# A post-norm attention and expert layer: experts' full blocks placed among the last tile's routing, and the last stage's root and inversion placed on two other engines

## The chip, the cores and the metric

The kernel runs on one core of one Trainium2 chip. The metric is the device time of one execution in microseconds; the time before is the median of three runs. Engines: TensorE (PE, with its weight loads PEld), VectorE (DVE), ScalarE (ACT), GpSimd (POOL) and SyncE (SP), which here issues DMAs.

## What is computed

One layer on x of shape [1, 2048, 128], all in float32:

```
x = layernorm(x + attention(x))        # 16 heads of 8, rope, causal, softmax, output projection
x = layernorm(x + experts(x))          # 8 experts, hidden 352, top 2 of a softmax of gate scores plus a bias

# experts: tokens sorted by expert, each row scaled by its score
h = silu(xe @ w1[e]) * (xe @ w3[e])
out[token] += h @ w2[e]
layernorm(x) = (x - mean) / sqrt(var + 1e-5)
```

## The kernel before

**Attention.** Queries go in four tiles of 512 (`TILES`), each in four groups of four heads: 16 steps. A step walks the keys in blocks of 128, and one such block for four heads is a quad; there are 160 (`QUADS`), 96 before tile 3. In quad t TensorE multiplies scores (`scores`), ScalarE takes exponentials, and TensorE weighs the values (`weigh`). Beside them TensorE computes tasks of raw scores for later steps (`max_task`), and VectorE reduces each to its row maxima (`reduce_max`, line 903); three PSUM banks turn between the two. `pace` spreads the tasks over the quads, four or five a quad in the stretch spoken of here; the last is done in quad 138.

**The order.** Every engine is one hand-ordered program, and semaphores join them. `side_jobs` gives a table of jobs by quad, which each engine reads in its own loop. A tile's jobs come after its last step: heads, attnT, proj, stats, norm, normT, gate, score, pick0, pick1, rank, place0, place1, scale. They finish the attention (transposes, output projection, layer norm), compute the gate's scores, pick two experts for each token, rank the tokens within each expert with a triangular matmul, and give each token and choice a slot in a DRAM array sorted by expert (`routed_rows`). Scale multiplies the rows by their scores, in eight groups of 128, and GpSimd scatters each with an indirect DMA (line 612). Tiles 0 to 2 have these jobs in the quads of the next tile. Tile 3's stand in quads 160 to 182, where no attention is left.

**The table.** From the number of tokens of each expert VectorE then computes for each of 39 blocks (`NBLK`, the most there can be) its expert and its first row (lines 1029 to 1051, `blk_tab`). SyncE writes one pad of 128 rows behind each expert's rows (line 498).

**Experts.** Block j: SyncE reads the block's row from the table (line 506) and loads its 128 rows (line 511; four places, so block j waits until block j-4 is transposed and its destinations are kept). TensorE transposes them (`rows_T`, line 1300), ScalarE copies that (line 799), VectorE copies the expert's two first matrices (`copy_weights`, line 1059). TensorE multiplies the two hidden products (`hidden_T`, line 1305), ScalarE applies silu to the first (line 812), VectorE multiplies both (line 1071), TensorE multiplies back (`down`, line 1315), ScalarE copies the result (line 805) and GpSimd stores it by token with an indirect DMA (line 662), keeping the destinations of a later block (line 655). On TensorE the order in block j is: first product of j, transpose of j+1, second product of j, `down` of j-1.

**Last stage.** SyncE loads both results of each token, for four tiles. GpSimd adds x (line 669), VectorE sums, takes moments (lines 1078 to 922), GpSimd computes (var + eps) to the power -0.5 (line 581), VectorE the shift (line 1082), ScalarE normalizes four blocks a tile (line 822), SyncE stores.

## Time and profile before

| what | value |
|---|---|
| median of three runs | 655.88 us (653.36 to 659.4) |
| the profiled execution | 663.02 us |
| its span, and its granted TensorE clock | 661.2 us, 0.933 |
| busy, share of the span: PE, DVE, ACT, POOL | 85%, 73%, 57%, 25% |
| the chain that ended last: PE, DVE, issue, POOL | 45%, 19%, 16%, 9% |
| DMA | 30.77 MB, mean 47 GB/s |

Times in the profile count from the start of the span. A matmul's end is modelled, so neighbours on TensorE overlap. What stands in brackets is the engine's idle time just before the instruction, and who ended it. PEclk is the granted TensorE clock as a share of 2.4 GHz; 0.50 is 1.2 GHz.

### The profile page before, as it was taken

Reading aid. Unit: us, or ns where it says so; the run is one execution under the profiler, and the core shown is the slowest. Engines: PE = TensorE matmul, PEld = TensorE weight load, DVE = VectorE, ACT = ScalarE, POOL = GpSimd, SP = SyncE. Lnnn points to the kernel's source line nnn. Section 1 sums busy time; section 2 is a strip of 40 time slices with the busy share of each in tenths; the row PEclk is TensorE's granted clock in tenths of the full one; section 3 lists DMA queues with packets and bytes.
Section 4 is the critical chain, followed back from the end, with each engine's and each line's share of the span. In section 5 each row is a group of like instructions: output and inputs, shape, how many; then the busy total and the mean of one; then the engine's idle time right before and its main releaser. Section 6 shows DMA issues by size and latency. Waiting matters only on the chain.

```text
span 661.2 us, 23059 instructions
## 1 busy us (share of the span) xinstructions
PE 560.6 (85%) x9534; PEld 339.2 (51%) x9534; DVE 479.5 (73%) x1094; ACT 377.4 (57%) x852; POOL 163.8 (25%) x250
## 2 busy tenths in 40 slices
PE   5679889989889989999999998999999407999940
PEld 2336345645446545455565463463433307999940
DVE  6968778889959899979989888889600352555525
ACT  2234337666547666667777675677899122444413
POOL 5725005010340010250000000610000042555645
PEclk9969889999979999999999998999999756999975
DMA  6533004010120101030101000000000021222233
GB/s 166 167 99 96 21 13 135 13 54 21 36 86 7 49 3 53 3 87 3 53 3 54 3 3 2 28 12 2 2 3 2 1 62 49 67 65 68 56 115 100
DMA packets 35252, 30.77 MB, mean 47 GB/s; under 512 B 4371, under 2 KB 32989, under 8 KB 35149
## 3 DMA queue, kind: packets, MB, share of 16 engines
q1 hardware_dynamic: 30336, 22.86, 12.1%
q0 software_dynamic: 2272, 4.72, 2.1%
q10 hardware_dynamic: 2540, 1.72, 0.9%
q8 instruction: 76, 1.25, 0.8%
q14 instruction: 28, 0.22, 0.1%
HBM read 12.80 MB, written 6.85 MB: 30 GB/s over the span
## 4 chain that ended last, share of the span: by engine, by line
PE 45%; DVE 19%; issue 16%; POOL 9%; SPq 3%; ACT 3%; DMA 3%; another core or an unknown queue 0%; POOLq 0%; ACTq 0%; DVEq 0%
PE bank L1246 13%; DVE mpart L903 12%; PE scoresT L1222 11%; PE bank L1152 9%; POOL expert_rows L662 6%; PE scoresT L1152 5%; ACT probs L750 1%; DMA xres<-in_L_attn_x 1%; POOL probs L655 1%; PE scoresT L1227 1%; PE bank L1187 1%; PE bank L1157 1%; POOL routed_rows L612 1%; DVE stats L917 1%; PE bank L1179 1%
## 5 line engine op out<-in xcount | busy, mean ns | idle before, releaser
L750 ACT ACTIVATE probs<-scoresT 128x512 f32<-128x512 f32 (+3 forms) x640 | 296.9, 550 | 125.8 <-PE scoresT L1222 63.7
L903 DVE TENSOR_REDUCE mpart<-bank 128x1 f32<-128x512 f32 (+3 forms) x432 | 247.8, 604 | 30.9 <-PE bank L1157 14.6
L1222 PE MATMUL scoresT<-QA,KA 110*32 110x512 bf16 (+3 forms) x2560 | 241.5, 352 | 5.4 <-ACT probs L750 3.6
L1152 PE MATMUL bank<-KA,QA 107*32 107x512 bf16 (+3 forms) x1728 | 174.2, 359 | 16.7 <-DVE mpart L903 11.8
L1246 PE MATMUL bank<-probs,vaug 128*9 128x512 f32 (+3 forms) x1280 | 153.0, 533 | 0.5 <-issue 0.3
L903 DVE TENSOR_REDUCE mpart<-scoresT 128x1 f32<-128x512 f32 (+1 forms) x208 | 125.8, 605 | 13.0 <-PE scoresT L1157 6.1
L1222 PEld LDWEIGHTS scoresT<-QA,KA 110*32 110x32 bf16 x2560 | 90.3, 96 | 72.8 <-ACT probs L750 36.0
L1152 PEld LDWEIGHTS bank<-KA,QA 107*32 107x32 bf16 x1728 | 60.1, 98 | 69.3 <-DVE mpart L903 44.4
L1152 PE MATMUL scoresT<-KA,QA 107*32 107x512 bf16 (+3 forms) x832 | 86.5, 357 | 7.9 <-DVE mpart L903 7.6
L1227 PE MATMUL scoresT<-mask_kq,identb 128*32 128x32 bf16 (+3 forms) x1024 | 69.4, 201 | 0.0
L590 POOL CAST msplit<-negm 128x16 bf16<-128x16 f32 x16 | 3.2, 198 | 266.4 <-DVE negm L910 266.4
L1305 PE MATMUL scoresT<-probs,late_use 128*128 128x128 f32 (+1 forms) x468 | 65.1, 282 | 0.4 <-ACT probs L799 0.4
L1305 PEld LDWEIGHTS scoresT<-probs,late_use 128*128 128x128 f32 (+1 forms) x468 | 58.4, 189 | 0.7 <-ACT probs L799 0.7
L1071 DVE TENSOR_TENSOR probs<-probs,scoresT 128x384 f32<-128x384 f32 x39 | 21.6, 554 | 40.8 <-ACT probs L812 25.5
L662 POOL DMA_INDIRECT expert_rows<-probs x39 | 40.5, 1039 | 37.2 <-ACT probs L805 36.9
L1227 PEld LDWEIGHTS scoresT<-mask_kq,identb 128*32 128x32 bf16 x1024 | 42.8, 97 | 10.8 <-issue 4.2
L1152 PEld LDWEIGHTS scoresT<-KA,QA 107*32 107x32 bf16 x832 | 29.1, 97 | 35.2 <-DVE mpart L903 25.3
L1157 PE MATMUL bank<-mask_qk,identb 128*32 128x32 bf16 (+3 forms) x692 | 46.8, 209 | 0.4 <-issue 0.3
L1246 PEld LDWEIGHTS bank<-probs,vaug 128*9 128x9 f32 x1280 | 35.3, 91 | 12.4 <-issue 0.6
L612 POOL DMA_INDIRECT routed_rows<-routed,r_slot x32 | 31.7, 991 | 21.7 <-ACT routed L789 12.9
L934 DVE RECIPROCAL recip<-bank 128x16 f32<-128x16 f32 x16 | 4.1, 254 | 41.8 <-PE bank L1187 41.5
L1315 PE MATMUL bank<-pro,probs 128*128 (+1 forms) x234 | 32.7, 275 | 0.1
(153 smaller groups left out, 503.3 us busy)
## 6 DMA issues: line engine op xcount, KB each, us to landing
KA<-late_use SPq DMA_DIRECT2D x27, 128.0 KB
QA<-pro SPq DMA_DIRECT2D x108, 32.0 KB
pro<-in_L_ffn_w SPq DMA_DIRECT2D x16, 176.0 KB, 2.4
probs<-routed_rows SPq DMA_DIRECT2D x39, 66.0 KB
pro<-const_cos_sin SPq DMA_DIRECT2D x8, 256.0 KB
pro<-expert_rows SPq DMA_DIRECT2D x4, 512.0 KB, 5.5
QA<-pro SPq DMA_DIRECT2D x18, 64.0 KB
xres<-in_L_attn_x SPq DMA_DIRECT2D x4, 256.0 KB, 7.8
```

The lines of the kernel that those rows point to most:

```text
L612: pool.indirect_dma_start(xs_dram, bass.IndirectOffsetOnAxis(ap=r_slot[:, i % 2, b, k:k + 1], axis=0), routed[:, r, :], None).then_inc(sca ...
L662: pool.indirect_dma_start(yt_dram, bass.IndirectOffsetOnAxis(ap=f_dst[:, j % (2 * PLACES), 0:1].bitcast(I32), axis=0), f_out[:, j % PLACES ...
L750: nc.scalar.activation(probs[:, t % 2, hh, q0:QT], st[:, st_bank(m), q0:QT], ACT.Exp, scale=SCALE).then_inc(exp_done, 1)
L903: V.tensor_reduce(mpart[:, n % 4, c, bb * G + hh:bb * G + hh + 1], max_bank(k)[:, 0:w], X, ALU.max).then_inc(max_read, 1)
L1071: V.tensor_tensor(f_hT[:, j % 2].rearrange("p c q -> p (c q)"), f_silu[:, j % 2, :], f_gate[j % 2], ALU.mult).then_inc(f_h_done, 1)
L1152: last = M.matmul(dst[own, 0:w], QA[0:SPAN, h, bb * P + lane * STRIP:bb * P + (lane + 1) * STRIP], KA[0:SPAN, h, c * QT:c * QT + w], start ...
L1157: last = M.matmul(dst[own, w - P + lane * STRIP:w], identb[:, own], mask_qk[:, lane * STRIP:P], start=False, stop=True, skip_group_check=True)
L1222: last = M.matmul(dst[own, q0:QT], KA[0:ROWS, h, kb * P + lane * STRIP:kb * P + (lane + 1) * STRIP], QA[0:ROWS, h, q0:QT], start=True, sto ...
L1227: last = M.matmul(dst[own, q0:q0 + (lane + 1) * STRIP], identb[:, own], mask_kq[:, 0:(lane + 1) * STRIP], start=False, stop=True, skip_gro ...
L1246: last = M.matmul(acc[hh * 32:hh * 32 + C + 1, q0:QT], vaug[:, kb, hh * GROUPS + RESIDUES[g], :], probs[:, t % 2, hh, q0:QT], start=kb == ...
L1305: last = M.matmul(dst[0:n, c * P:(c + 1) * P], f_w[:, j % 2, k, c * P:c * P + n], f_xT[:, j % 2, :], start=True, stop=True)
L1315: last = M.matmul(f_out_bank[j % 2], f_hT[0:n, j % 2, c, :], w2[0:n, bass.ds(e, 1), c, :], start=c == 0, stop=c == FC - 1)
```

## The change

**Blocks.** The first 16 blocks (`FULL`) are those that tiles 0 to 2 fill wholly whatever the routing, taken expert by expert. Their part of the table is computed early, by VectorE in quads 116 to 119 (jobs `table` 0 to 3), and their rows are loaded from there on. The experts' loop now starts right after quad 160. Tile 3's jobs stand in it at half-block steps, one job a half: in block 0 heads and attnT, block 1 proj and stats, block 2 norm and normT, block 3 gate and score, block 4 the two picks, block 5 rank and place0, block 6 place1 and the first of eight scale-and-scatter steps (`send`), which go on to block 10. The table for blocks 16 to 38 is computed in blocks 6 to 8, and needs tile 3. SyncE writes the pads after the load of block 15 and then waits for all scatters. The copied weights move to the memory of the probabilities, and the loaded rows to free memory, since tile 3's jobs still use the old places; the second output bank changes as well.

**Last stage.** ScalarE takes sqrt(var + eps), VectorE the reciprocal and the shift; GpSimd only adds. In the last tile VectorE normalizes three of the four blocks itself, and the tile is stored in two DMAs.

The core of the diff; the moved code of `table` is given by its head and its last step:

```diff
+FULL = (TOPK * (T - QT) - E * (P - 1)) // P
-TAIL = 26
+HALVES = 2
+TABLE_PIECES = 4
+BY_SCALAR = 1
...
+    for d, kind in enumerate(("attnT", "proj", "stats", "norm", "normT", "gate", "score", "pick0", "pick1", "rank", "place0", "place1")):
+        put(QUADS + 2 + d, kind, TILES - 1)
+    for r in range(BPT * TOPK):
+        put(QUADS + 14 + r, "send", r)
+    for d in range(TABLE_PIECES):
+        put(FIRST_QUAD[GROUPS * (TILES - 1)] + 20 + d, "table", d)
+        put(QUADS + 14 + d, "table", TABLE_PIECES + d)
...
+        f_in, f_dst, f_xT = beside(PLACES, W), beside(2 * PLACES, 4), beside(2, P)
+        f_silu, f_hT, f_out = after(2, FC * P), after(2, FC, P), after(PLACES, D)
+        f_w = after(4, F).rearrange("p (s j) f -> p s j f", s=2)
...
             for j in range(NBLK):
+                if j == FULL:
+
+                    sp.wait_ge(pad_first_ready, 1)
+                    for e in range(E):
+                        row = sp.value_load(pad_first[0:1, e:e + 1], min_val=0, max_val=E * CAP - P)
+                        sp.dma_start(xs_dram[bass.ds(row, P), :], padrow[:, e, :]).then_inc(pads_written, 16)
+
+                    sp.wait_ge(tab_done, 2)
+                    sp.wait_ge(spares_written, 16)
+                    sp.wait_ge(pads_written, 16 * E)
+                    sp.wait_ge(scattered, 16 * BLOCKS * TOPK)
...
             for j in range(NBLK):
+                tail_jobs(QUADS + 1 + HALVES * (j + 1))
                 pool.wait_ge(f_out_copied, j + 1)
...
+                tail_jobs(QUADS + 2 + HALVES * (j + 1))
...
                 if j + 1 < NBLK:
                     copy_rows_T(j + 1)
+                jobs(QUADS + 1 + HALVES * j)
                 if j:
                     copy_out(j - 1)
+                jobs(QUADS + 2 + HALVES * j)
...
+            def deviation(i):
+                act.wait_ge(var_done, TILES + i + 1)
+                nc.scalar.activation(y_dev[:, i], mv[:, i, :, 1], ACT.Sqrt, bias=eps[:, 0:1]).then_inc(y_dev_done, 1)
...
+            def table(late, piece):
...
+                n, j0 = (NBLK - FULL, FULL) if late else (FULL, 0)
+                first = r_base[:, (TILES if late else TILES - 1) % 2, :]
...
+                    V.tensor_scalar(blk_tab[:, 0, j0:j0 + n], blk_f[:, 0, 0:n], float(E - 1), None, ALU.min).then_inc(tab_done, 1)
...
                 if j + 1 < NBLK:
                     copy_weights(j + 1)
+                for kind, n in JOBS.get(QUADS + 1 + HALVES * j, []):
+                    job(kind, n)
...
+            def invert(i):
+
+                dve.wait_ge(y_dev_done, i + 1)
+                V.reciprocal(rstd[:, i], y_dev[:, i]).then_inc(rstd_done, 1)
...
+            for b in range(BY_SCALAR, BPT):
+                last = V.tensor_scalar(y_out[:, TILES - 1, b, :], total[:, b, :], mv[:, TILES - 1, b, 0:1], rstd[:, TILES - 1, b:b + 1],
+                                       ALU.subtract, ALU.mult)
+            last.then_inc(y_rest_done, 1)
...
             pe.wait_ge(expert_w_loaded, 16 * 4 * E)
-            pe.wait_ge(side_read, len(JOB_NO))
             pe.wait_ge(tab_done, 1)
+            pe.wait_ge(exp_done, G * QUADS)
```

ScalarE, from the last attention's copy (L757 before, L818 after) on. Before, tile 3's jobs (attnT, normT, gate, scale) stand ahead of the table for silu and the first block:

```order
L774 ACTIVATE attnT<-bank 128x512 [waits side_ready]
L777 ACTIVATE late_use<-bank 128x512 [waits side_ready]
L780 ACTIVATE r_exp<-r_shift 128x32 [waits r_shifted]
L789 ACTIVATE routed<-xres,r_gate 128x128 [waits scattered,pool_const,r_placed]
L789 ACTIVATE routed<-xres,r_gate 128x128 x7
L792 ACT_TABLE_LOAD
L792 ACTIVATE act_scratch<-minus_half 128x1
L799 ACTIVATE probs<-bank 128x128 [waits f_xT_ready]
L812 ACTIVATE probs<-scoresT 128x384 [waits f_up_ready]
```

After, the first silu (L853) stands right behind the table load, and the jobs stand between a block's copies; the gate's exponential (L794) now has a table load before it and one behind:

```order
L839 ACTIVATE pro<-bank 128x128 [waits f_xT_ready]
L853 ACTIVATE probs<-scoresT 128x384 [waits f_up_ready,pv_done]
L839 ACTIVATE pro<-bank 128x128 [waits f_xT_ready]
L786 ACTIVATE attnT<-bank 128x512 [waits side_ready]
...
L791 ACTIVATE late_use<-bank 128x512 [waits tab_done,side_ready]
L853 ACTIVATE probs<-scoresT 128x384 [waits f_h_done,f_up_ready]
L839 ACTIVATE pro<-bank 128x128 [waits f_gate_ready,f_xT_ready]
L794 ACT_TABLE_LOAD
L794 ACTIVATE r_exp<-r_shift 128x32 [waits r_shifted]
L845 ACTIVATE probs<-bank 128x128 [waits f_out_ready]
L853 ACT_TABLE_LOAD [waits f_h_done]
```

Tile 3's attnT copy moved from before the first block to behind its first silu, and two table loads joined.

VectorE, tile 3's layer norm. Before it stands alone (L947 the projection's sum, L917 to L922 moments, L954 the normalized rows):

```order
L947 TENSOR_TENSOR late_use<-bank,xres 128x512 [waits res_added,side_ready]
L917 BN_STATS stats<-late_use 128x6 [waits side_read]
L917 BN_STATS stats<-late_use 128x6 x3
L920 BN_AGGR mv<-stats 128x2 [waits dve_step]
L920 BN_AGGR mv<-stats 128x2 x3
L922 TENSOR_SCALAR var_eps<-mv 128x4 [waits dve_step]
L954 TENSOR_SCALAR xres<-late_use,mv,rstd 128x128 [waits rstd_done]
L954 TENSOR_SCALAR xres<-late_use,mv,rstd 128x128 x3
```

After, in blocks 1 and 2, with the weight copies (L1149) and the product (L1164) between its parts:

```order
L1009 TENSOR_TENSOR late_use<-bank,xres 128x512 [waits res_added,side_ready]
L1164 TENSOR_TENSOR probs<-probs,scoresT 128x384 [waits f_gate_ready,f_silu_done]
L976 BN_STATS stats<-late_use 128x6 [waits side_read]
...
L979 BN_AGGR mv<-stats 128x2 [waits dve_step]
...
L984 TENSOR_SCALAR var_eps<-mv 128x4 [waits dve_step]
L1145 TENSOR_LOAD blk_tab
...
L1149 COPY probs<-pro 128x352
...
L1149 COPY probs<-pro 128x352
L1016 TENSOR_SCALAR xres<-late_use,mv,rstd 128x128 [waits rstd_done]
...
L1164 TENSOR_TENSOR probs<-probs,scoresT 128x384 [waits f_out_ready,f_gate_ready,f_silu_done]
```

The same steps now share the engine with two blocks, and each must wait its turn in that order.

SyncE, the pads (L498 before, L520 after). Before, they stand ahead of all loads of blocks:

```order
L497 TENSOR_LOAD pad_first [waits pad_first_ready]
...
L498 ISA
L498 DMA routed_rows<-padrow 128x132
...
L506 TENSOR_LOAD blk_tab [waits pads_written,scattered,spares_written,tab_done]
...
L511 ISA
```

After, they stand behind the load of block 15, which itself waits for block 11's transpose, and ahead of that of block 16:

```order
L531 ISA [waits f_dst_kept,f_xT_ready]
L531 DMA pro<-routed_rows 128x132
L519 TENSOR_LOAD pad_first [waits pad_first_ready]
...
L520 ISA
L520 DMA routed_rows<-padrow 128x132
...
L526 TENSOR_LOAD blk_tab [waits pads_written,scattered,spares_written,tab_done]
...
L531 ISA [waits f_dst_kept,f_xT_ready]
L531 DMA pro<-routed_rows 128x132
```

The pads' eight issues (one is shown) moved into the loop of loads.

## Rows read from the trace of the kernel before

**Rows 1.** Windows, core 0: stretch, length, busy us (instructions) of each engine, PEclk, DMA
```profile
514.00:549.00 35.00, 5.85 (x41) 4.63 (x37) 15.15 (x72) 5.95 (x14) 9.35 (x11) 0.61 0.11 33
549.00:557.00 8.00, 7.63 (x40) 7.34 (x41) 2.11 (x6) 1.87 (x6) 0.66 (x4) 0.58 0.21 52
557.00:636.00 79.00, 78.29 (x703) 77.92 (x701) 41.63 (x108) 34.79 (x111) 46.31 (x73) 1.00 0.22 60
```

**Rows 2.** Chain that ended last: start us, us, what; the last scatter
```profile
544.01 2.26 DMA routed_rows<-routed,r_slot
```

**Rows 3.** Timeline between attention and experts: start us, us, engine, line, what
```profile
514.10 0.60 ACT L757 ACTIVATE osb<-bank 128x512 f32<-128x512 f32 x1 [0.53 <-PE bank L1246]
...
533.52 2.44 ACT L789 ACTIVATE routed<-xres,r_gate 128x128 f32<-128x128 f32 x8 [5.90 <-DVE r_slot L1002]
...
534.72 8.12 SPq L498 DMA_DIRECT2D routed_rows<-padrow  x8
...
535.99 1.28 ACT L792 ACT_TABLE_LOAD   x1
...
537.28 0.20 ACT L792 ACTIVATE act_scratch<-minus_half 128x1 f32<-128x1 f32 x1
...
547.07 21.20 SPq L511 DMA_DIRECT2D probs<-routed_rows  x13
...
548.99 0.45 PE L1300 MATMUL bank<-ident,probs 128*128 128x128 f32 x1 [17.37 <-DMA probs<-routed_rows]
...
549.48 0.28 ACT L799 ACTIVATE probs<-bank 128x128 f32<-128x128 f32 x1 [11.99 <-PE bank L1300]
```

**Rows 4.** Timeline, transposes of blocks 3 and 38; groups by form, 560 to 630
```profile
556.94 0.27 PE L1300 MATMUL bank<-ident,probs 128*128 128x128 f32 x1
...
630.76 0.27 PE L1300 MATMUL bank<-ident,probs 128*128 128x128 f32 x1
...
L1059 DVE COPY late_use<-pro 128x352 f32 x66 | 19.7, 340 | 7.1 <-issue 6.9
L1071 DVE TENSOR_TENSOR probs<-probs,scoresT 128x384 f32<-128x384 f32 x34 | 18.8, 554 | 25.2 <-ACT probs L812 24.0 <-PE scoresT L1305 1.3
```

**Rows 5.** Windows of tile 3's chain; timeline of two small steps and a wide one
```profile
514.10:533.50 19.40, 5.80 (x36) 4.59 (x36) 8.87 (x47) 2.02 (x4) 1.17 (x2) 0.69 0.00 0
...
528.76 0.19 DVE L979 TENSOR_TENSOR r_tmp<-r_biased,r_one 128x32 f32<-128x32 f32 x1
528.99 0.19 DVE L980 SCALAR_TENSOR_TENSOR r_tmp<-r_tmp,iota_e 128x32 f32<-128x32 f32 x1
...
536.02 0.48 DVE L1042 TENSOR_TENSOR osb<-iota_b,n_f 128x312 f32<-128x312 f32 x1
```

**Rows 6.** DMA issues: line, engine, count, KB each, median us to landing
```profile
routed_rows<-padrow SPq DMA_DIRECT2D x8, 66.0 KB, 1.7
```

**Rows 7.** Windows (columns as rows 1) and timeline in the quads before the early table
```profile
416.00:418.00 2.00, 1.32 (x20) 0.46 (x24) 2.00 (x5) 0.84 (x2) 1.80 (x4) 1.00 0.01 4
420.00:424.00 4.00, 4.00 (x76) 1.70 (x72) 3.75 (x7) 2.64 (x6) 3.21 (x5) 1.00 0.07 21
...
416.68 0.40 PE L1152 MATMUL bank<-KA,QA 107*32 107x512 bf16 x4 [0.69 <-DVE mpart L903]
```

**Rows 8.** Timeline and windows around a wait of TensorE for a maximum
```profile
402.00 0.58 PE L1152 MATMUL scoresT<-KA,QA 107*32 107x512 bf16 x4 [1.43 <-DVE mpart L903]
...
402.00:403.00 1.00, 1.00 (x16) 0.62 (x20) 1.00 (x2) 0.00 (x0) 0.00 (x0) 0.55 0.00 0
```

**Rows 9.** Timeline of the last stage
```profile
642.60 1.26 POOL L669 TENSOR_TENSOR pro<-pro,xres 128x512 f32<-128x512 f32 x1 [5.42 <-DMA pro<-expert_rows]
...
646.19 1.42 POOL L581 TENSOR_TENSOR rstd<-var_eps,minus_half 128x4 f32<-128x4 f32 x1 [0.48 <-DVE var_eps L922]
...
654.04 3.18 ACT L822 ACTIVATE pro<-pro,shift_by,rstd 128x128 f32<-128x128 f32 x8 [0.58 <-DVE shift_by L1082]
...
655.07 0.16 DVE L1082 SCALAR_TENSOR_TENSOR shift_by<-mv,rstd 128x4 f32<-128x4 f32 x1 [1.06 <-POOL rstd L581]
```

More of the change, by code:

```diff
@@ L203, in side_jobs @@
             assert MAX_QUAD[n] + 2 < FIRST_QUAD[n]
-    for i in range(TILES):
+    for i in range(TILES - 1):
         t = FIRST_QUAD[GROUPS * (i + 1)]
@@ L624, in _ @@
             pool.wait_ge(xT_ready, TILES)
-            for t in range(QUADS + TAIL):
+            for t in range(QUADS + 1):
                 for n in range(STEPS):
@@ L741, in _, with jobs @@
             shift(0)
-            for t in range(QUADS + TAIL):
+            def jobs(t):
+                for kind, i in JOBS.get(t, []):
+                    if kind == "shift":
+                        shift(i)
+                    if kind == "attnT":
+                        act.wait_ge(side_ready, JOB_NO[kind, i] + 1)
+                        nc.scalar.activation(attnT[:], side[:].rearrange("p (b q) -> p b q", b=BPT), ACT.Copy).then_inc(side_read, 1)
+                    if kind == "normT":
+                        act.wait_ge(side_ready, JOB_NO[kind, i] + 1)
+                        if is_last(i):
+                            act.wait_ge(tab_done, 1)
+                        nc.scalar.activation(x1T, side[:].rearrange("p (b q) -> p b q", b=BPT), ACT.Copy).then_inc(side_read, 1)
+                    if kind == "gate":
+                        act.wait_ge(r_shifted, i + 1)
+                        nc.scalar.activation(r_exp[:], r_shift[:], ACT.Exp).then_inc(r_exped, 1)
+                    if kind == "send":
+                        b, k = i // TOPK, i % TOPK
+                        act.wait_ge(r_placed, TILES)
+                        act.wait_ge(pool_const, 2)
+                        act.wait_ge(scattered, 16 * BPT * TOPK * (TILES - 1))
+                        nc.scalar.activation(routed[:, i, 0:D], xres[:, (TILES - 1) * BPT + b, :], ACT.Identity,
+                                             scale=r_gate[:, b, k:k + 1]).then_inc(rows_scaled, 1)
+            for t in range(QUADS + 1):
                 if t < QUADS:
@@ L768, in _ @@
                     round_second(TILES - 1, 1)
[L769 to L790 removed]
+                jobs(t)
             nc.scalar.activation(act_scratch[:], minus_half[:, 0:1], ACT.Silu)
@@ L814, in _, with normalize @@
                     copy_rows_T(j + 1)
+                jobs(QUADS + 1 + HALVES * j)
                 if j:
                     copy_out(j - 1)
+                jobs(QUADS + 2 + HALVES * j)
             copy_out(NBLK - 1)
-            for i in range(TILES):
-                act.wait_ge(shift_done, i + 1)
-                for b in range(BPT):
-                    last = nc.scalar.activation(y_out[:, i, b, :], y_in[:, i, b, 0:D], ACT.Identity, scale=rstd[:, i, b:b + 1], bias=shift_by[:, i, b:b + 1])
-                last.then_inc(y_done, 1)
+            nc.scalar.activation(act_scratch[:], eps[:], ACT.Sqrt)
+            def deviation(i):
+                act.wait_ge(var_done, TILES + i + 1)
+                nc.scalar.activation(y_dev[:, i], mv[:, i, :, 1], ACT.Sqrt, bias=eps[:, 0:1]).then_inc(y_dev_done, 1)
+            def normalize(i, b):
+                return nc.scalar.activation(y_out[:, i, b, :], y_in[:, i, b, 0:D], ACT.Identity, scale=rstd[:, i, b:b + 1], bias=shift_by[:, i, b:b + 1])
+            deviation(0)
+            for i in range(TILES - 1):
+                act.wait_ge(shift_done, i + 1)
+                for b in range(BPT - 1):
+                    normalize(i, b)
+                deviation(i + 1)
+                normalize(i, BPT - 1).then_inc(y_done, 1)
+            act.wait_ge(shift_done, TILES)
+            for b in range(BY_SCALAR):
+                last = normalize(TILES - 1, b)
+            last.then_inc(y_done, 1)
         @block.vector
@@ L920, in moments @@
                     last = V.bn_aggr(mv[:, w, b, :], stats[:, w, b, :])
-                link(last)
-                V.tensor_scalar(var_eps[:, w], mv[:, w, :, 1], EPS, None, ALU.add).then_inc(var_done, 1)
+                if n >= TILES:
+                    last.then_inc(var_done, 1)
+                else:
+                    link(last)
+                    V.tensor_scalar(var_eps[:, w], mv[:, w, :, 1], EPS, None, ALU.add).then_inc(var_done, 1)
             def job(kind, i):
@@ L1015, in _ @@
             V.memset(acc[:], 0.0).then_inc(dve_const, 1)
-            for t in range(QUADS + TAIL):
+            for t in range(QUADS + 1):
                 if t < QUADS:
@@ L1267, in _ @@
             pe.wait_ge(qk_read, 4 * (TILES - 1))
-            for t in range(QUADS + TAIL):
+            for t in range(QUADS + 1):
                 ahead = list(range(tasks_done(t - 1), tasks_done(t))) if t < QUADS else []
@@ L1326, in _ @@
                     rows_T(j + 1)
+                for kind, n in JOBS.get(QUADS + 1 + HALVES * j, []):
+                    job(kind, n)
                 pe.wait_ge(f_w_copied, 2 * j + 2)
@@ L1332, in _ @@
                     down(j - 1)
+                for kind, n in JOBS.get(QUADS + 2 + HALVES * j, []):
+                    job(kind, n)
             down(NBLK - 1)
```

184 lines of the change are left out of this document (100 added, 84 removed).

## The prediction

> **What bounds the kernel now.** I began with the windows by stage, because the page's shares average over stages with different limits. [rows 1] show the three that matter. From 514 to 549 TensorE is busy 5.85 of 35 us: the last tile is routed there, a chain of small steps in which every engine waits for another. From 557 to 636 TensorE is busy 78.29 of 79 us at full clock while VectorE has 41.63: the experts' loop is bound by TensorE. Between them, 549 to 557, it is busy at a granted clock of 0.58.
>
> Next I read the chain of waits and the timeline for what joins these stages. After the attention's last matmul ScalarE copies its result at 514.10. The scaling of the routed rows begins at 533.52; eight scatters follow on GpSimd, the last lands at 546.27, SyncE issues the first block's load at 547.07, and TensorE transposes it at 548.99, after 17.37 us of waiting [rows 2, 3]. So 34.9 us lie between attention and experts. In them SyncE also writes eight pad rows, spread over 8.12 us.
>
> The loop's period comes from the transposes of two blocks, 556.94 and 630.76: 73.82 over 35 blocks is 2.109 us [rows 4]. By form, VectorE spends there 0.59 us on a pair of weight copies (19.7 us for 33 pairs: 0.60), 0.55 on the product, and some 0.21 on loading the block's expert, together 1.35 of the 2.11 us.
>
> **The change, part by part.** All 39 blocks and all steps of the routing remain. What is removed is that they stand one after the other.
>
> *Start of block 0.* Its rows are loaded during attention, so TensorE can transpose at 514.1. ScalarE needs 0.60 for the copy out, 1.28 for the table load, 0.20 for the first use of the table and 0.27 for the copy of the transpose: the first hidden product starts at about 516.5 [rows 3].
>
> *Blocks 0 to 10, with the routing between their halves.* From below TensorE bounds them: 11 x 2.11 = 23.2, plus the routing's matmuls. It was busy 5.80 us with these, partly at half clock [rows 5]; I count 4.7 at full clock. That gives the transpose of block 11 at 516.5 + 27.9 = 544.4. From above, with nothing overlapped, the old chain of 19.4 us and the table of 5.5 us come on top of the blocks: 516.5 + 23.2 + 24.9 = 564.6. I follow VectorE, which now carries both. Its routing work was 15.15 us in 514 to 549, less four weight copies of 0.3, that is 13.95 [rows 1]. The late table compares 184 numbers a row instead of 312, four operations of 0.48 less 0.15 each, which leaves 13.3; some 50 gaps of 0.03 between linked operations (starts 0.22 apart, durations 0.19) make it 14.8 [rows 5]. With nine blocks at 1.35 it has 27.0 us to do before block 8's product is through. In the old chain VectorE was busy 8.87 of 19.40 us and waited 10.5 [rows 5]; the blocks' copies and products now fill part of that, the waits for projection, GpSimd's root and ScalarE stay. I take two thirds, 7 us. VectorE began at 514.2, so block 8 is through at 548.2 and TensorE transposes block 11 at 549.8. This is 3.0 us a block instead of 2.1. The exponential needs two more table loads on ScalarE, 1.28 each; ScalarE is busy 34.79 of 79 us in the loop [rows 1], and the second load lies beside VectorE's scores and first pick, so I count only part of the first, inside the 7 us.
>
> *Block 16, the first that needs tile 3.* Without a wait it is transposed 5 x 2.11 later, at 560.35. But SyncE's eight pads stand behind the load of block 15, which waits for the transpose of block 11, done at 550.1. The pads go out from 551.0 to 559.1 (the old 8.12 us), the last one issued at 558.8 lands 1.7 later [rows 6], at 560.5, and from the last condition to the transpose it took 548.99 - 546.27 = 2.7 [rows 2, 3]. So block 16 starts at 563.2, a stall of 2.8 us. GpSimd is close behind: eight scatters of 1.27 from 542.1 with four of its own expert stores (some 1.5 each) between them end at 556.6, and land at 558.9. The bounds are 0 and 6.
>
> *The rest.* 22 blocks x 2.109 = 46.4: block 38 is transposed at 609.6, where it was 630.76. Minus 21.2 us.
>
> *The early table, inside tile 3's attention.* 25 more VectorE operations in four quads, 116 to 119: 21 of 0.2 and four wider ones of 0.28 make 5.3 us. There VectorE is the tight engine: busy 2.00 of 2 us and 3.75 of 4 [rows 7]. One placing step just before, 0.82 us with the gaps, already left TensorE waiting 0.69 for the maxima. The three banks of maxima hide about one reduction, and the later narrow quads leave about 1 us free. I take half, plus 2.7 us, with bounds 0 and 5.3.
>
> *Clock.* When TensorE waited 1.43 us for VectorE at 400.6 to 402.0, the granted clock fell to half right behind it, 0.55 in 402 to 403 [rows 8]. The old loop's start at half clock cost 556.94 - 548.99 - 3 x 2.11 = 1.6 us over three blocks [rows 3, 4], and goes away if block 0 starts warm; my count from block 0 holds no such cost. New waits come in blocks 1 to 10, at block 16 and in the early table. I add 2.0 us, a bit more than one such start, with bounds 0 and 33 (the slower rival, below).
>
> *Last stage.* GpSimd does both the addition (1.26) and the root (1.42), so a tile takes 2.8 us; after the last shift, at 655.07, ScalarE still ends two tiles, 654.04 + 3.18 = 657.2 [rows 9]. With root on ScalarE and inversion on VectorE the addition no longer waits. VectorE then needs per tile 0.70 for the sum, 1.31 for the moments and 0.40 for the inversion, 2.4 with gaps, from 643.9: ready at 654.0 in the old clock. Three blocks on VectorE at 0.28 end at 654.9. That is 2.3 less; a second small store behind it costs 0.4. Minus 1.9, bounds 0 and -3. Its table load hides behind the last store and the loading of the sums.
>
> The sum: -21.2 + 2.7 + 2.0 - 1.9 = -18.4 us. The profiled execution took 663.02, of which the span is 661.2; it becomes 644.6. The shown runs have a median of 655.88, 7.1 below it. Taking the same difference from the median gives **637.5**.
>
> **The Trainium skill, two places.** ScalarE took 1.28 us for the table load at 535.99 and ran the next activation at 537.28, with no further gap [rows 3]. The Trainium skill, "ScalarE: Activation LUTs", section "What ACT_TABLE_LOAD costs", puts a switch of sets at 1283 ns plus a drain of about 1380 ns. The load agrees with the trace, the drain does not show. By the page the two switches in block 3 to 4 would be 2.8 us dearer on ScalarE, and the sum 640.3. The other is "TensorE: Matmul & The Clock Gate", section "A second HAM failure mode: psum-queue depth-cycling": short pauses between groups of matmuls let the clock swing between its levels, so that they cost more than their length. It speaks against this change, whose blocks are interleaved with waits, and the dip at 402 agrees with it. The first rival is this case.
>
> **Rivals.** *The clock swings through the shared blocks.* The loop is TensorE's, so at half clock a block costs up to 2 x 2.11 = 4.2 us. Were half of blocks 0 to 10 run so, TensorE would need 23.1 + 11.6 us for them and 7 for the routing's matmuls, and block 11 came at 558.2: 8.4 late, of which 2.0 are counted, so 644. For it: the dip of [rows 8]. Against it: at 514 to 520 TensorE was only half busy, and the mean clock over 514.1 to 533.5 is still 0.69 [rows 5], because it fell only after it had stopped.
>
> *GpSimd's queue decides.* If a scatter of routed rows lands behind expert stores, or the shared blocks run faster than I think, its eight scatters end last, and block 16 comes 4 us later: 641.5. For it: 556.6 is only 2.5 us ahead of the pads. Against: landings took 2.26.
>
> *Overlap nearly perfect.* The waits vanish behind the blocks and TensorE binds from the start, block 11 at 544.4: 5.4 less, 632. For it: TensorE needs only 27.9 us. Against: VectorE's 27.0 us of work and its order, fixed by hand.
>
> *Slower.* TensorE stays at half clock from block 0 to 15 because each pause renews it. Then block 11 comes at 516.5 + 11 x 4.2 + 9.4 = 572.1, which is 22.3 late, and blocks 11 to 15 lose 5 x 2.1: 33 in all, 31 of them not counted, 668. It outweighs the gain from nine blocks at half clock beyond my count. Against it: at half clock TensorE would have no pauses left, and in the old start it came back to full in such a stretch.
>
> *No effect*, if the overlap only moves the wait for tile 3 to block 16: it would have to grow from 2.8 to 21 us, which needs scatters landing at 581. Nothing in the rows does that.
>
> **How the numbers follow.** Forecast 0.50, overlap nearly perfect 0.15, clock 0.17, GpSimd's queue 0.12, slower 0.03, no effect 0.03. The forecast's own range is 633 to 642. The better rival with no stall at block 16 gives 629, and the clock with part of its bound gives 647: the range is 629 to 647. A measurement of this kernel tells about 1% (6.5 us) from no change. Faster by over 1% are the first four cases, 0.94; within 1% 0.03; slower 0.03.
>
> **What would show it.** Right: TensorE's first hidden product about 2.5 us after the last attention matmul; blocks 0 to 10 at about 3.0 us each with VectorE nearly always busy; one TensorE wait of 2 to 4 us for the load of block 16, its releaser a DMA; then 2.11 us a block; 2 to 3 us more TensorE waiting for maxima around quads 116 to 119; a last stage 2 us shorter. Wrong: a period near 4 us in the shared blocks (clock), a wait at block 16 over 6 us (GpSimd or pads), or ScalarE idle for over 1.3 us behind a table load (drain).

## The result and the profile after

| kernel | median, 12 runs each | the profiled execution | its span and clock |
|---|---|---|---|
| before | 657.09 us (653.36 to 662.52) | 663.02 us | 661.2 us, 0.933 |
| after | 649.63 us (645.8 to 653.23) | 646.6 us | 644.8 us, 0.952 |

The ratio is 0.9871, with a 95% interval of 0.9844 to 0.9898: 8.5 us faster (6.7 to 10.3), where 18.4 were forecast. Measured again (label a_same), it took 644.45 against 655.52, a ratio of 0.9846 (0.9807 to 0.9885), 10.1 us.

The two profiled executions are 16.4 us apart, twice what the medians are. The profile of before is longer than each of its timed runs, that of after 3.0 below its median. The stages show where. From the first exponential of the attention to that of quad 116 the kernel before took 369.4 us and after 364.9, though nothing differs there; ten of the twelve experiments took 360.4 to 361.0, 363.1 and 364.3 the others. The profile of before is at half clock for 17.1 us of this part, the thirteen others for 3.4 to 10.5. This is its longest stretch; after shows full clock over about the same work (windows of both kernels, columns as in [rows 1]):

```profile
190.00:197.00 7.00, 6.48 (x64) 2.54 (x58) 2.96 (x7) 2.71 (x6) 1.50 (x2) 0.53 0.40 114
```
```profile
186.00:193.00 7.00, 5.17 (x74) 1.90 (x74) 3.07 (x7) 3.73 (x7) 3.25 (x4) 1.00 0.49 146
```

So 4.5 of the 16.4 us are chance, as no program difference stands behind them. I therefore compare stages, each measured from its own start.

| stage | before | after | a_same | forecast of the change |
|---|---|---|---|---|
| first exponential of quad 116 to that of 139 | 60.3 | 64.1 | 64.1 | +2.7 |
| last attention copy to transpose of block 38 | 116.7 | 103.8 | 105.5 | -19.2 (21.2 less, 2.0 for the clock) |
| transpose of block 38 to the end | 30.4 | 28.0 | 27.9 | -1.9 |

The sums are -11.5 and -9.9 (forecast -18.4). The experts gained 12.9 and 11.2 us; there most is missing.

*Windows of after by stage, as [rows 1].*

```profile
513.00:520.00 7.00, 4.90 (x29) 4.52 (x29) 2.60 (x9) 3.43 (x7) 0.00 (x0) 0.76 0.08 23
520.00:526.00 6.00, 4.73 (x41) 4.41 (x39) 4.19 (x17) 1.95 (x7) 2.58 (x4) 1.00 0.12 33
526.00:534.00 8.00, 7.18 (x39) 7.03 (x40) 3.73 (x16) 4.13 (x7) 1.76 (x3) 0.65 0.07 19
534.00:553.00 19.00, 14.92 (x124) 13.83 (x123) 14.45 (x66) 7.84 (x26) 11.62 (x17) 0.97 0.21 58
...
561.00:568.00 7.00, 2.53 (x23) 2.31 (x22) 1.86 (x5) 1.50 (x5) 2.19 (x3) 0.85 0.21 61
568.00:575.00 7.00, 6.91 (x42) 6.92 (x43) 2.30 (x6) 1.69 (x6) 2.83 (x6) 0.66 0.26 67
575.00:616.00 41.00, 41.00 (x371) 41.00 (x371) 22.14 (x58) 18.27 (x59) 24.56 (x40) 1.00 0.22 61
```

The 35 us in which TensorE had 5.85 busy [rows 1] are gone: from 513 on it works on blocks. VectorE, which I had taken for nearly always busy, comes nearest to that from 534 on, with 14.45 of 19, and has 3.73 of 8 us in 526 to 534, where TensorE is the busy engine, at 0.65. Then come two losses: 561 to 568 with TensorE idle, and 568 to 575 at 0.66.

*Timeline of after, from the attention's end to block 16: start us, us, engine, line, what; idle time before in brackets.*

```profile
512.99 0.60 ACT L818 ACTIVATE osb<-bank 128x512 f32<-128x512 f32 x1 [0.53 <-PE bank L1351]
...
515.32 1.65 PE L1410 MATMUL scoresT<-pro,probs 128*128 128x128 f32 x6 [2.10 <-ACT pro L839]
...
526.82 0.66 PE L1298 MATMUL bank<-ident,xres 128*128 128x128 f32 x4 [2.09 <-DVE xres L1016]
...
528.85 1.28 ACT L794 ACT_TABLE_LOAD   x1
529.68 1.63 PE L1410 MATMUL scoresT<-pro,probs 128*128 128x128 f32 x6
...
530.32 0.23 ACT L794 ACTIVATE r_exp<-r_shift 128x32 f32<-128x32 f32 x1 [0.18 <-DVE r_shift L1022]
...
552.82 0.27 PE L1405 MATMUL bank<-ident,pro 128*128 128x128 f32 x1
...
554.37 8.07 SPq L520 DMA_DIRECT2D routed_rows<-padrow  x8
...
557.06 1.09 POOL L641 DMA_INDIRECT routed_rows<-routed,r_slot  x1 [0.30 <-issue]
...
561.26 0.27 PE L1405 MATMUL bank<-ident,pro 128*128 128x128 f32 x1
...
566.30 2.65 SPq L531 DMA_DIRECT2D pro<-routed_rows  x3
...
568.09 0.47 PE L1405 MATMUL bank<-ident,pro 128*128 128x128 f32 x1 [4.56 <-DMA pro<-routed_rows]
```

Block 0 starts as forecast: the first hidden product 2.3 us behind the attention's copy. Block 11 is transposed at 552.82, 39.8 us behind it (41.5 in a_same), where 35.7 were forecast. Block 15 follows four blocks later at 561.26, and block 16 at 568.09 instead of 563.37: a stall of 4.7 us (4.4 in a_same). The pads are what it waits for, not the scatters: the last scatter leaves GpSimd at 558.15, the last pad is issued at 562.44, and SyncE's own list of waits has this row:

```profile
SPq L524 <- DMA routed_rows<-padrow: 3.0, 1, 3.0
```

From there to block 38 it takes 48.7 us, 2.3 more than before's 46.4 for the same 22 blocks; it starts at half clock.

*Last stage of after, its last tile (before: [rows 9]).*

```profile
640.36 0.30 ACT L866 ACTIVATE y_dev<-mv,eps 128x4 f32<-128x4 f32 x1
640.56 1.03 ACT L870 ACTIVATE pro<-pro,shift_by,rstd 128x128 f32<-128x128 f32 x2
640.69 0.18 DVE L1172 RECIPROCAL rstd<-y_dev 128x4 f32<-128x4 f32 x1 [0.36 <-ACT y_dev L866]
640.90 0.16 DVE L1174 SCALAR_TENSOR_TENSOR shift_by<-mv,rstd 128x4 f32<-128x4 f32 x1
640.98 0.85 DVE L1186 TENSOR_SCALAR pro<-pro,mv,rstd 128x128 f32<-128x128 f32 x3
...
642.28 0.51 SPq L545 DMA_DIRECT2D out<-pro  x1
```

Root to shift took 1.42 us on GpSimd for its part alone [rows 9]; here root, inversion and shift end 0.70 after the root began.

### The profile page after: what moved, and what is told of

The parts are those of the page before. It is cut to its first block, busy times and chain, and to the rows that moved or that the text cites. A ratio compares the mean times of both kernels' runs of the same rounds, so it can differ in the third digit from the quotient of the medians.

```text
span 644.8 us, 23111 instructions
## 1 busy us (share of the span) xinstructions
PE 561.9 (87%) x9534; PEld 341.8 (53%) x9534; DVE 482.5 (75%) x1124; ACT 380.8 (59%) x857; POOL 158.3 (25%) x248
## 4 chain that ended last, share of the span: by engine, by line
PE 48%; DVE 23%; issue 9%; POOL 7%; ACT 7%; SPq 3%; DMA 2%; DVEq 1%; POOLq 0%; ACTq 0%
PE bank L1351 14%; DVE mpart L962 13%; PE scoresT L1327 11%; PE bank L1257 9%; ACT probs L811 5%; PE scoresT L1257 5%; POOL expert_rows L702 5%; PE scoresT L1410 1%; PE bank L1292 1%; PE scoresT L1332 1%; DMA xres<-in_L_attn_x 1%; PE bank L1262 1%; SPq L455 1%; POOL pro L684 1%; PE bank L1284 1%
## 5 line engine op out<-in xcount | busy, mean ns | idle before, releaser
L962 DVE TENSOR_REDUCE mpart<-bank 128x1 f32<-128x512 f32 (+3 forms) x432 | 247.4, 603 | 29.1 <-PE bank L1262 13.4
L1410 PE MATMUL scoresT<-pro,probs 128*128 128x128 f32 (+1 forms) x468 | 67.6, 287 | 4.7 <-issue 2.6
L1410 PEld LDWEIGHTS scoresT<-pro,probs 128*128 128x128 f32 (+1 forms) x468 | 60.3, 194 | 5.2 <-issue 2.9
L702 POOL DMA_INDIRECT expert_rows<-probs,pro x39 | 39.7, 1017 | 74.3 <-ACT probs L845 71.7
L1149 DVE COPY probs<-pro 128x352 f32 x78 | 24.1, 351 | 38.4 <-issue 35.2
L1332 PEld LDWEIGHTS scoresT<-mask_kq,identb 128*32 128x32 bf16 x1024 | 43.7, 98 | 10.7 <-issue 4.2
L1164 DVE TENSOR_TENSOR probs<-probs,scoresT 128x384 f32<-128x384 f32 x39 | 21.6, 554 | 29.8 <-ACT probs L853 18.4
L1424 PE MATMUL bank<-pro,probs 128*128 (+1 forms) x234 | 34.3, 284 | 0.8 <-DVE probs L1164 0.7
```

Source lines behind the costliest of these rows:

```text
L702: pool.indirect_dma_start(yt_dram, bass.IndirectOffsetOnAxis(ap=f_dst[:, j % (2 * PLACES), 0:1].bitcast(I32), axis=0), f_out[:, j % PLACES ...
L962: V.tensor_reduce(mpart[:, n % 4, c, bb * G + hh:bb * G + hh + 1], max_bank(k)[:, 0:w], X, ALU.max).then_inc(max_read, 1)
L1149: V.tensor_copy(f_w[:, j % 2, k, :], w[:, bass.ds(e, 1), :].rearrange("p e f -> p (e f)")).then_inc(f_w_copied, 1)
L1332: last = M.matmul(dst[own, q0:q0 + (lane + 1) * STRIP], identb[:, own], mask_kq[:, 0:(lane + 1) * STRIP], start=False, stop=True, skip_gro ...
L1410: last = M.matmul(dst[0:n, c * P:(c + 1) * P], f_w[:, j % 2, k, c * P:c * P + n], f_xT[:, j % 2, :], start=True, stop=True)
L1424: last = M.matmul(f_out_bank[j % 2], f_hT[0:n, j % 2, c, :], w2[0:n, bass.ds(e, 1), c, :], start=c == 0, stop=c == FC - 1)
```

## The experiments

Twelve kernels, each timed against the kernel before. In the table of stages, "to 3/6/11" is the time from the last attention copy to the transpose of that block.

### Early table alone, and moved

b_table116: the kernel before, with the 25 operations of the early table in quads 116 to 119 (their result is not used).

```diff
+    for d in range(TABLE_PIECES):
+        put(FIRST_QUAD[GROUPS * (TILES - 1)] + 20 + d, "table", d)
...
+                if kind == "table":
+                    table(0, i)
```

> The kernel before with one addition: the 25 operations of the early table in quads 116 to 119, their result unused and overwritten later. Theory 1 (the early table costs much of the missing gain, because VectorE is saturated there): 5 to 8 us slower than before, ratio 1.008 to 1.012, with several TensorE waits for maxima right after 416 us and a clock dip. Theory 2 (the early table costs what I forecast or less, the loss is in the shared blocks and at block 16): 0 to 3 us slower, ratio 1.000 to 1.005.

Measured: 658.59 against 655.19 us, ratio 1.0062 (1.0036 to 1.0089), 4.1 us slower (2.4 to 5.8), which lies between the two theories. Quads 116 to 139 took 64.3 us. TensorE's waits for a maximum from quad 116 on, in the lists of waits over the same quads, first of before, then of after:

```profile
PE bank L1152 <- DVE mpart L903: 0.7, 1, 0.7
```
```profile
PE bank L1257 <- DVE mpart L962: 3.3, 4, 1.0
PE scoresT L1257 <- DVE mpart L962: 0.5, 1, 0.5
```

Five waits, 3.8 us in all, instead of one of 0.7. The stage is 3.8 to 4.0 us longer, so some three quarters of the early table's counted 5.3 us come through. The whole delay is there by quad 125, 29.1 us behind quad 116 instead of 25.3, and it is the same 3.8 us at quad 139: the quads behind it, narrow ones among them, give nothing back.

a_table146: the change, with the early table in quads 146 to 149.

```diff
-        put(FIRST_QUAD[GROUPS * (TILES - 1)] + 20 + d, "table", d)
+        put(FIRST_QUAD[GROUPS * (TILES - 1)] + 50 + d, "table", d)
```

> The changed kernel with the early table moved to quads 146 to 149, where VectorE has no maxima left to reduce; all else the same. Theory 1: 5 to 8 us faster than the changed kernel, ratio to before near 0.977. Theory 2: 0 to 3 us faster, ratio 0.983 to 0.987.

Measured: 641.74, ratio 0.9802 (0.977 to 0.9833), which again lies between the theories: 4.5 us under the result's ratio, 2.9 under that of a_same. Quads 116 to 139 are back at 60.3 us, and from there to the last attention copy it takes 39.0 us, as in every other profile. Behind the last maxima the same work costs nothing.

### Pads ahead of block 13's load

a_pads13: SyncE writes the pads ahead of the load of block 13 (`PADS_AT`), not of 16, and waits for them where it did.

```diff
-                if j == FULL:
+                if j == PADS_AT:
 
                     sp.wait_ge(pad_first_ready, 1)
...
+                if j == FULL:
                     sp.wait_ge(tab_done, 2)
```

> The changed kernel with SyncE's eight pads written ahead of the load of block 13 instead of block 16. Theory of the stall (pads behind the load of block 15 hold up block 16 for 4.6 us, and the clock falls behind it): the wait at block 16 falls under 1 us, the half-clock stretch behind it goes, 5 to 7 us faster than the changed kernel, ratio to before near 0.977. Rival (GpSimd's scatters end about as late, so they take the pads' place): the wait stays at 3 us or more and the gain is under 2 us.

Measured: 635.55, ratio 0.9724 (0.9683 to 0.9765). Its timeline: the pads and the load of block 13 behind them, then the transposes of blocks 15, 16 and 17:

```profile
540.43 8.03 SPq L521 DMA_DIRECT2D routed_rows<-padrow  x8
549.27 0.36 SPq L533 DMA_DIRECT2D pro<-routed_rows  x1
```
```profile
557.47 0.27 PE L1407 MATMUL bank<-ident,pro 128*128 128x128 f32 x1
559.58 0.27 PE L1407 MATMUL bank<-ident,pro 128*128 128x128 f32 x1
561.69 0.27 PE L1407 MATMUL bank<-ident,pro 128*128 128x128 f32 x1
```

No stall; the 22 blocks take 46.4 us again, and the experts' stage 95.9 instead of 103.8 and 105.5. The ratio falls by 0.0147 against the result (0.0122 against a_same): 8 to 10 us for moving eight DMA issues, more than the 5 to 7 expected. The stall (4.7 and 4.4 us) and what was lost behind it (2.3 and 2.6) make 7.0 us of it against either profile. The other 0.8 to 2.5 us arise before block 11, which comes at 39.0; they aren't shown to come from the pads, as block 11 came at 38.5 in a_table146 with the pads in the old place.

### Last stage alone

b_last: the kernel before with the new last stage (root on ScalarE, inversion and three blocks on VectorE, two stores), nothing else.

```diff
+            def deviation(i):
...
+            def invert(i):
```

> The kernel before with the change's last stage alone. As forecast: 1.9 us faster, ratio 0.997; in the profile the stretch from the last expert transpose to the end is 2 to 2.5 us shorter than the 30.4 of before. Rival: the second store and the table load eat it, no difference.

Measured: 652.35, ratio 0.9962 (0.9943 to 0.9981), 2.5 us. From block 38 to the end 27.9 us instead of 30.4.

### The change again, and both moves together

> The changed kernel once more, for a second profile of it and its time on the chip of the next three. By the stages of the traces so far (attention 3.8 us longer, experts 12.9 shorter, last stage 2.4 shorter) it should be 11.5 us faster than before, by its twelve runs 8.5. If the stages of a second profile differ (experts' part over 105 us from the last attention copy to the transpose of block 38), the shared blocks vary from run to run and explain the rest; if they are the same, the ratio should come out nearer 0.983.

Measured: see the result. The stage of the experts differs by 1.7 us between two profiles of one kernel. The grain is coarser than that: a_table146, which has the same program from quad 150 on, took 100.1 us there, with block 11 at 38.5 and a stall of 3.2 us. Its profiled execution (635.65) is also its fastest, 6.1 us under its median. So one profile tells the stage of the experts to some 5 us, and block 11 to 3.

a_both: early table in quads 146 to 149 and pads ahead of block 13's load.

> The changed kernel with both moves: the early table in quads 146 to 149 and the pads ahead of block 13's load. If the two costs are independent, the gains add: 4.5 and 9.6 us, ratio to before 0.965 to 0.967 (633 us). If one hides behind the other, no better than 0.972.

Measured: 635.75, ratio 0.971 (0.9673 to 0.9747). The profile has both gains (60.3 and 95.6 us), but in the timed runs it can't be told from a_pads13 alone, and the 0.965 to 0.967 expected was missed. The difference of the two ratios is 0.0014, known to some 0.0055 (3.6 us): neither a gain of nothing nor the 3.8 us of the traces can be excluded.

### What makes blocks 0 to 10 long

a_hoist: in the change, VectorE's register load of block j+2's expert stands right behind block j's product, not behind the routing's small steps.

```diff
+                if j + 2 < NBLK:
+                    e = expert_of(j + 2)
                 for kind, n in JOBS.get(QUADS + 1 + HALVES * j, []):
```

> The changed kernel with VectorE's load of a block's expert number moved from behind a job of tile 3 to ahead of it. Theory (the load waits for the job's last step and then costs 0.8 us of VectorE instead of 0.2, in five or six of blocks 2 to 8, and VectorE binds there): the gaps of 0.78 to 0.94 before the weight copies go, block 11 is transposed 2 to 3.5 us earlier, but since the pads start earlier as well the whole gains 2 to 3.5 us, ratio 0.982 to 0.984. Rival (other handovers bind the shared blocks): the gaps go and block 11 comes less than 1 us earlier.

Measured: 643.2, ratio 0.9832 (0.9785 to 0.988). Groups by form, weight copies over 40 us, after and a_hoist:

```profile
L1149 DVE COPY probs<-pro 128x352 f32 x24 | 7.7, 361 | 32.0 <-issue 28.8 <-DVE n_i L1089 0.9 <-DVE r_gate L1062 0.8
```
```profile
L1151 DVE COPY probs<-pro 128x352 f32 x24 | 7.6, 357 | 1.8 <-issue 1.3
```

(26.8 of the 28.8 are the first copy, which stood idle since the attention.) The waits of 0.8 behind n_i, r_gate and others are gone. Blocks 6 to 11 took 14.9 us instead of 16.3 (a_same 18.0), but blocks 3 to 6 took 15.0 instead of 13.4, with 10.2 us at half clock instead of 6.8. So block 11 came at 39.9, not 2 to 3.5 us earlier. In the time it can't be told from the change.

a_noexp: the gate's exponential of tile 3 is a plain copy, so that no table has to be loaded in blocks 3 and 4. It leaves out the exponential for 512 of the 2048 tokens, whose gate weights are other numbers; all steps stay.

```diff
-                        nc.scalar.activation(r_exp[:], r_shift[:], ACT.Exp).then_inc(r_exped, 1)
+                        nc.scalar.activation(r_exp[:], r_shift[:], ACT.Copy if is_last(i) else ACT.Exp).then_inc(r_exped, 1)
```

> The changed kernel, tile 3's exponential replaced by a copy, which removes the two table loads within block 3 and 4 (the gate's weights of tile 3 become other numbers; the number of blocks and all steps remain). If the table loads are hidden beside VectorE, as forecast, under 1 us. If they bind (ScalarE 2.6 us longer, or 5.3 with the drain that the Trainium skill gives in ScalarE: Activation LUTs, What ACT_TABLE_LOAD costs), block 6 comes 2 to 5 us earlier.

Measured: 646.59, ratio 0.9851 (0.981 to 0.9893), as the change itself (0.9846, measured beside it); block 6 at 23.3 us and block 11 at 41.5, where a_same has 23.6 and 41.5. Both table loads are hidden.

a_fill: block 1's product back is computed four times, so that TensorE's wait at 524.7 to 526.8 is filled.

```diff
-                for c in range(FC):
+                for c in [c for _ in range(4 if j == 1 else 1) for c in range(FC)]:
```

> The changed kernel with one edit: block 1's product back is computed four times instead of once in block 2 (each pass starts the sum afresh, so the result is the same). TensorE has a wait of 2.1 us right behind it (for the normalised rows of tile 3), after which the granted clock is half for 6.8 us, from 528.4. Theory c (the half clock behind that wait costs time in blocks 3 to 5): with the wait filled by 2.0 us of matmuls the clock stays full there, the matmuls of blocks 3 and 4 take 0.83 us a group instead of 1.49 to 1.65, block 6's transpose, 23.5 us after the last attention copy in the changed kernel, comes 1.5 to 3 us earlier, and the ratio to the kernel before falls from 0.985-0.987 to about 0.982. Rival d (the handovers of the routing between engines set the pace, and TensorE at half clock still keeps up): block 6 comes within 0.7 us of 23.5 although the clock is full, or later by up to 2 us, and the ratio stays at 0.985.

Windows 528 to 534, after and a_fill:

```profile
528.00:534.00 6.00, 6.00 (x31) 5.85 (x30) 2.17 (x10) 3.64 (x7) 0.82 (x1) 0.53 0.06 14
```
```profile
528.00:534.00 6.00, 5.77 (x50) 5.31 (x48) 3.23 (x16) 4.76 (x10) 2.83 (x5) 1.00 0.17 47
```

In this stretch the clock is at 2.4 GHz, and TensorE gets through 50 matmuls instead of 31. Block 6 comes at 20.7 us instead of 23.5, in spite of 18 matmuls more. But the filled wait isn't shown to be the reason. a_both has the same wait, unfilled:

```profile
520.25 0.66 PE L1300 MATMUL bank<-ident,xres 128*128 128x128 f32 x4 [2.09 <-DVE xres L1018]
```

It too kept the full clock behind it (1.00 over 521 to 527, with 51 matmuls), and its block 6 came at 20.9. In the nine other kernels with this wait (2.1 to 2.3 us), half clock followed. What is shown is the price: from block 3 to block 6 it took 10.5 us in a_fill and 10.6 in a_both without half clock, 12.0 in a_pads13 with 3.4 us of it, 13.2 to 13.6 in seven profiles with 6.8, and 15.0 in a_hoist with 10.2. So each us at half clock costs some 0.4 us there. Much of that is given back, as other waits then come later (1.9 us for the mask instead of 0.8): block 11 comes at 38.2 in a_fill and 38.6 in a_both, inside the grain. The profiled execution was the fastest of the six (641.53); their median is 645.88, ratio 0.9845 (0.9798 to 0.9892), where 0.982 was expected. A gain in the time isn't shown.

a_spread: the late table in every second half-block step.

```diff
-        put(QUADS + 14 + d, "table", TABLE_PIECES + d)
+        put(QUADS + 14 + 2 * d, "table", TABLE_PIECES + d)
```

> The changed kernel with one edit: the four pieces of the late table stand in every second half-block step from block 6 on (blocks 6 to 9), not in four consecutive ones (blocks 6 to 8). Theory v (the late table makes VectorE the bound of blocks 7 to 9, whose periods are 3.6 and 4.4 us): the periods there fall to about 2.6 to 3.2 us, and block 11's transpose, 39.8 us after the last attention copy in the changed kernel (41.5 in its second run), comes 1 to 2 us earlier, at 38 to 39. The pads then still stand behind the load of block 15, so the stall at block 16 stays 4 to 5 us and the ratio falls by 0.002 at most. Rival: VectorE has the same work in all until block 10, so the time is only moved from blocks 8 and 9 to blocks 9 and 10, and block 11 stays at 39.5 to 41.5.

Measured: 646.21, ratio 0.9856 (0.9808 to 0.9904). Block 11 at 37.8, of which 1.2 arose before the table, where block 0 ran at full clock in this execution; that leaves it inside the grain. Blocks 6 to 11 took 15.5 us instead of 16.3 and 18.0.

### The moves put together

a_both_hoist: a_both and the register load moved. a_all: the late table spread as well.

> Three edits on the changed kernel: early table in quads 146 to 149, pads ahead of block 13's load, and VectorE's load of the expert number moved right behind the product of the block before. From the runs so far: no stall at block 16, block 38 about 95 us after the last attention copy, early table at no cost (quad 116 to 139 in 48.6 us), ratio 0.970 (0.9673 to 0.9747 without the third edit). If the register load binds (theory e) 1 us less, 0.969; if not (rival) 0.971.

> The three edits of the run beside it and the late table spread over blocks 6 to 9. Theory v: 1 to 2 us less in blocks 7 to 10 than there, and because nothing stalls at block 16 this comes out at the end: ratio 0.968. Rival: no difference to the run beside it beyond 0.5 us in the stage and 0.001 in the ratio.

| kernel | median | ratio to before | to 3 / 6 / 11 | 6 to 11 | stage of the experts |
|---|---|---|---|---|---|
| after | 649.63 | 0.9871 (0.9844 to 0.9898) | 10.1 / 23.5 / 39.8 | 16.3 | 103.8 |
| a_same | 644.45 | 0.9846 (0.9807 to 0.9885) | 10.1 / 23.6 / 41.5 | 18.0 | 105.5 |
| a_table146 | 641.74 | 0.9802 (0.977 to 0.9833) | 8.9 / 22.3 / 38.5 | 16.2 | 100.1 |
| a_pads13 | 635.55 | 0.9724 (0.9683 to 0.9765) | 10.2 / 22.2 / 39.0 | 16.8 | 95.9 |
| a_both | 635.75 | 0.971 (0.9673 to 0.9747) | 10.2 / 20.9 / 38.6 | 17.8 | 95.6 |
| a_both_hoist | 634.84 | 0.9672 (0.9619 to 0.9725) | 10.1 / 23.7 / 39.0 | 15.2 | 97.7 |
| a_all | 632.55 | 0.9651 (0.9602 to 0.9699) | 8.9 / 22.5 / 36.2 | 13.7 | 95.6 |

a_all is the fastest, 3.5% under the kernel before and clear of the change; of its four moves the pads' is the one that alone moves the time far. Both small ones show in blocks 6 to 11: the four kernels with one or both took 13.7 to 15.5 us there, the seven others 16.2 to 18.2. In a_all the blocks arrive sooner than GpSimd can scatter: its last scatter starts at 550.67, SyncE waits 3.4 us for it to land, and the transpose of block 16 waits again. a_both_hoist has the same wait, 1.07 us, against the expectation that nothing stalls there.

```profile
550.67 0.95 POOL L643 DMA_INDIRECT routed_rows<-routed,r_slot  x1 [0.30 <-issue]
...
556.70 0.33 PE L1412 MATMUL bank<-ident,pro 128*128 128x128 f32 x1 [1.10 <-DMA pro<-routed_rows]
```

That is the rival of GpSimd's queue, once the pads are out of its way.

## Why the prediction missed

The direction and the places were those forecast; the size was not: 8.5 us instead of 18.4, and 649.63 lies outside the range of 629 to 647. By its steps:

- *Start of block 0*, 2.4 us behind the copy: measured 2.3. It did not start warm in the sense I had counted: its first hidden product took 1.65 us, at half clock, behind a wait of 2.10.
- *Blocks 0 to 10 at 3.0 us each.* This is the step that failed first. Measured 39.8 and 41.5 us to block 11 instead of 35.7: a term too small by 4.1 to 5.8 us. I let VectorE set the pace and took 7 us for its waits; the work was counted right, the waits were not. In 513 to 553 of after VectorE was busy 24.97 us and idle 15.0, where the same work in the forecast's 35.7 us would leave 10.7. Two parts of it are seen. VectorE's register load stood four times 0.8 us behind a small step, and the late table stood in one piece: with one or both moved, blocks 6 to 11 took 13.7 to 15.5 us, in all kernels without them 16.2 to 18.2. With both, block 11 came at 36.2, of which 1.2 is a block 0 that happened to run at full clock. The half clock in blocks 3 to 5 costs 2.7 to 2.8 us at block 6, but little of that is left at block 11 (38.6 in a_both without it, 38.5 in a_table146 with it). These are single profiles; how the sum splits among the parts stays open.
- *Table loads hidden*: held. The exponential waited 0.18 us behind the load (528.85 and 530.32 in the timeline), and taking both loads away gained nothing. The drain of about 1380 ns which the Trainium skill, "ScalarE: Activation LUTs", section "What ACT_TABLE_LOAD costs", adds to a switch did not show: the load began 0.02 us behind the activation before it, and the second one, at 532.92, was followed by silu at 534.21.
- *Stall at block 16, 2.8 us, from the pads.* The cause was right, shown by a_pads13; the size was 4.7 in after and 4.4 in a_same. Between the last pad's issue and block 16's transpose I had 4.1 us, from 559.1 to 563.2; it took 5.65, from 562.44 to 568.09, because SyncE waited 3.0 us for the pads to land instead of the 1.7 of [rows 6]. This landing varies: over the seven profiles with the pads in this place SyncE waited 1.3 to 3.1 us and the stall was 3.2 to 4.7 us.
- *22 blocks at 2.109 behind it.* They took 48.7 and 49.0 instead of 46.4, at half clock behind the stall, and 46.4 again in a_pads13 and a_both without one. This is part of the clock term, 2.0 for everything; behind the stall alone it was 2.3 to 2.6 (in a_fill, where TensorE waited 3.03 us, the clock held and 0.3 were lost; in a_table146, with 3.06, it was 1.4). The Trainium skill, "TensorE: Matmul & The Clock Gate", section "A second HAM failure mode: psum-queue depth-cycling", tells of a bf16 kernel in which frequent short idle times between groups of matmuls make the clock swing, at a cost in throughput. The trace agrees in kind, for single and longer gaps of float32 work: half clock followed the gap of 4.56 us, with 2.3 us lost beyond it. The rival in which half of blocks 0 to 10 run at half clock came part of the way: 10.2 of 40 us.
- *Early table, +2.7.* Measured +3.8 in both profiles of the change, +4.0 in the trace and +4.1 (2.4 to 5.8) in the time of b_table116. I let half of the 5.3 us vanish, partly in the later narrow quads; these gave nothing back.
- *Last stage, -1.9.* Measured -2.4 in the trace, -2.5 (1.2 to 3.7) in the time of b_last.

One sum of the prediction is off by its own terms: eight scatters of 1.27 and four stores of 1.5 from 542.1 on end at 558.3, not 556.6, and land at 560.5, as late as the pads. GpSimd's queue was a closer rival than the forecast makes it. (And for the case of no effect, a wait of 21 us at block 16 puts the scatters' landing near 579, not 581.) In after the last scatter left GpSimd at 558.15 and the pads still came last.

With the measured terms in place of the forecast's: the experts -12.9, the early table +3.8, the last stage -2.4, together -11.5 for the profile of after; -9.9 for a_same. The timed runs say -8.5 and -10.1.

The 6.3 us that the experts miss in after are 4.1 at block 11, 1.9 of stall and 2.3 of clock behind it, less the 2.0 that I had added for the clock; the 8.0 in a_same are 5.8, 1.6 and 2.6, less 2.0. So the step that failed most is the length of the shared blocks, by the term for VectorE's waits, and next the stall with its cold clock. They add up: the pads' chain starts only when block 11 is transposed, and from there to block 16 it took 13.7 to 15.7 us in the seven profiles, early block 11 or late, so that what block 11 is late comes through. With the pads moved away, block 38 came 95.9 us behind the attention, where the forecast had 95.5 with a stall in it and 97.5 with the clock's 2.0: there a longer stretch of shared blocks and a missing stall cancel, which is luck and not a right forecast.

## What to carry to other kernels

When a wait is to be hidden by starting other work early, list everything that stands in program order between that work and the data it will need at the seam: eight pad writes that nobody had to have late were worth more here than any single tuning of the overlapped part. Price a TensorE wait of a few microseconds with the slower matmuls that may follow it, not with its length alone. And compare stages between traces, each from its own start, before trusting the difference of two spans; a second profile of the same kernel shows how many microseconds of a stage are chance, here up to 5.

## What the runs showed of the hardware

- A wait of 2.1 us of TensorE at 524.7 to 526.8 was followed by half clock from 528.4 for 6.8 us. Of ten kernels with this wait (2.1 to 2.3 us), nine show half clock behind it, for 3.4, 6.8 or 10.2 us, and one, a_both, none. With 18 matmuls put into the wait (a_fill) there was none either. Behind the wait of 4.56 us at block 16 the mean clock over the next 7 us was 0.66.
- VectorE's weight copy, which needs a register load first, starts 0.78 us behind the end of a small step and 0.21 behind a product:

```profile
548.95 0.60 DVE L1149 COPY probs<-pro 128x352 f32 x2 [0.78 <-DVE blk_f L1107]
...
551.45 0.61 DVE L1149 COPY probs<-pro 128x352 f32 x2 [0.21 <-issue]
```

- The attention from its first exponential up to quad 116, where all kernels do the same steps, took 360.4 to 369.4 us in fourteen profiles; it ran at half clock for 3.4 to 17.1 us in all. The stretch from quad 116 to 139, at full clock, took 60.3 us in each of the six profiles without an early table in it and 64.1 to 64.3 in the eight with it.
